# Output projection, second norm and expert choice of the first batch as pieces beside the last attention iteration, with hand-placed memory

## What was changed

The blocks of attention, the third stage and the experts become one block. The buffers get fixed addresses, so that those of the third stage lie in what attention's first batch, the projection weights and the normalised input leave free. In the last attention iteration, TensorE runs one piece after each of the units 8 to 29: both groups' output projections of the first batch (`op`), the transposes back (`ty`), the first group's transposes for the logits (`th`) and its logits (`lg`). All of these use the one PSUM bank of the projections. ScalarE empties them ahead of the next unit's work, and VectorE adds, norms and chooses experts there. What is left of the four groups (`AFTER`, `stage_after`) follows behind attention in a fixed order and over three banks. Stores and loads move accordingly, and each store of a group gets its own semaphore.

```diff
--- before.py
+++ after.py
...
+        HOME = -(-nc.sbuf_base // 64) * 64
+
+        def at(offset, name, shape, dt=F32):
+
+            return nc.alloc_sbuf_tensor_at(name, shape, dt, offset=HOME + offset)
+
+        KB = 1024
...
+        woT = at(0, "woT", [P, KD, D])
+        oT = [at((8 + 8 * u) * KB, f"oT{u}", [P, KD, GN]) for u in range(2)]
+        xs = [at(o * KB, f"xs{u}", [P, GT, D]) for u, o in enumerate((24, 38))]
+        gw = at(32 * KB, "gw", [P, KD, E])
+        yT = at(46 * KB, "yT", [P, KD, GN])
+        h2 = at(54 * KB, "h2", [P, GT, D])
+        h2T = at(62 * KB, "h2T", [P, KD, GN])
+        hot = at(70 * KB, "hot", [P, GT, TOPK * E]).rearrange("p t (k e) -> p t k e", e=E)
...
+        BESIDE = {}
+        for n in range(4):
+            BESIDE[8 + n] = ("op", 0, n)
+            BESIDE[12 + n] = ("ty", 0, n)
+            BESIDE[16 + n] = ("op", 1, n)
+            BESIDE[21 + n] = ("th", 0, n)
+            BESIDE[26 + n] = ("ty", 1, n)
+        BESIDE[25] = ("lg", 0, 0)
+
+        def four(kind, it):
+            return [(kind, it, n) for n in range(4)]
+
+        AFTER = [("pos", 0, 0), *four("th", 1), ("lg", 1, 0), *four("op", 2), ("pos", 1, 0), *four("ty", 2),
+                 *four("op", 3), *four("th", 2), *four("ty", 3), ("lg", 2, 0), ("pos", 2, 0), *four("th", 3),
+                 ("lg", 3, 0), ("pos", 3, 0)]
+        AFTER_BANKS = (7, 4, 5)
+        bank_of, one_before, in_bank = {}, {}, {}
+        for n, key in enumerate([BESIDE[u] for u in sorted(BESIDE)] + AFTER):
+            bank_of[key] = P_BANK if n < len(BESIDE) else AFTER_BANKS[(n - len(BESIDE)) % len(AFTER_BANKS)]
+            one_before[key] = in_bank.get(bank_of[key])
+            in_bank[bank_of[key]] = key
...
+                def beside_last():
+
+                    sp.wait_ge(p_ready, ALL_P)
+                    sp.dma_start(woT[:, :, :], wo).then_inc(wo_in, 16)
+                    load_x(0)
+                    sp.wait_ge(o_stored[0], DSTART + 16 * NG)
+                    load_oT(0)
+                    load_oT(1)
+                    sp.dma_start(gw[:, :, :], gatew).then_inc(w3_in, 16)
+                    sp.wait_ge(s_ready, LAST_IT * NU)
+                    load_x(1)
+                    store_x1(0)
+                    store_h2(0)
+                    sp.wait_ge(out_base[0], 16)
+                    load_x(2)
+                    store_x1(1)
...
+                    if last:
+                        beside_last()
...
+                sp.wait_ge(y_mm, 2 * KD)
+                load_oT(2)
+                load_weights(sp, wbuf[0], shgu[0], shd[0], sh_in)
+                load_oT(3)
+                store_h2(1)
+                sp.wait_ge(out_base[1], 16)
+                load_x(3)
+                sp.wait_ge(sh_lo, len(PIECES_OF_W))
+                load_weights(sp, wbuf[0], shgu[1], shd[1], sh_in)
+                store_x1(2)
+                store_h2(2)
+                store_x1(3)
+                store_h2(3)
+                sp.wait_ge(sh_lo, len(PIECES_OF_W) * HALVES)
+                load_weights(sp, wbuf[0], wgu[0], wd[0], w_in[0])
...
+                def piece(key):
+
+                    kind, it, n = key
+                    bank = bank_of[key]
+                    if one_before[key] is not None:
+                        wait_emptied(one_before[key])
+                    elif bank == P_BANK:
+                        for q in (NP - 2, NP - 1):
+                            pe.wait_ge(p_free[q % 2], emptied(LAST_IT, q))
+                    else:
+                        m = max(m for m in range(len(uses)) if BANKS[m % 2] == bank)
+                        pe.wait_ge(t_free[m % 2], START + use_no(LAST_IT, m) + 1)
+                    if kind == "op":
+                        if n == 0:
+                            pe.wait_ge(wo_in, 16)
+                            pe.wait_ge(oT_in[it % 2], (it // 2 + 1) * 16)
+                        for k in range(KD):
+                            last = nc.tensor.matmul(psum[:, bank, :], woT[:, k, n * P:(n + 1) * P], oT[it % 2][:, k, :],
+                                                    start=(k == 0), stop=(k == KD - 1))
+                        last.then_inc(y_mm, 1)
+                    elif kind == "ty":
+                        pe.wait_ge(y_out, it * KD + KD)
+                        for j in range(KD):
+                            last = nc.tensor.transpose(psum[:, bank, j * P:(j + 1) * P], yT[:, j, n * P:(n + 1) * P],
+                                                       ident[:, :])
+                        last.then_inc(yt_mm, 1)
...
+                        if last and n in BESIDE:
+                            piece(BESIDE[n])
...
-                pe.wait_ge(wo_in, 16)
-                pe.wait_ge(bg_ready, 1)
-                output_projection(0)
-                turn_y(0)
-                output_projection(1)
-                for it in range(NGRP):
-                    turn_h(it)
-                    turn_y(it + 1)
-                    logits(it)
-                    output_projection(it + 2)
-                    positions(it)
+                for key in AFTER:
+                    piece(key)
...
-                pe.wait_ge(pos_read, NGRP)
-                pe.wait_ge(h2_out, 16 * NGRP)
+                pe.wait_ge(o_done, START + (LAST_IT + 1) * TB)
...
-                act.wait_ge(bg_ready, 1)
-                keep_y(0)
-                deviation(0)
-                keep_y(1)
-                round_shared(0)
-                for it in range(NGRP):
...
+                def beside(n):
+
+                    if n == 9:
+                        act.wait_ge(bg_ready, 1)
+                    kind, it, j = BESIDE.get(n - 1, (None, 0, 0))
+                    if kind == "op":
+                        keep_y(it, j)
+                    elif kind == "th":
+                        keep_h(it, j)
+                    if n == 17:
+                        deviation(0)
+                    elif n == 27:
+                        exp_logits(0)
+
+                def stage_after():
+                    deviation(1)
                     for k in range(KD):
-                        nc.scalar.copy(h2T[:, k, :], psum[:, T_BANKS + k, :]).then_inc(h2t_out, 1)
-                    deviation(it + 1)
-                    act.wait_ge(r_sub, it + 1)
-                    nc.scalar.activation(lexp[:, :, :], lsub, ACT.Exp).then_inc(r_exp, 1)
-                    keep_y(it + 2)
-                    if it + 1 < HALVES:
-                        round_shared(it + 1)
+                        keep_h(1, k)
+                    exp_logits(1)
+                    for j in range(KD):
+                        keep_y(2, j)
+                    round_shared(0)
+                    keep_y(3, 0)
+                    keep_y(3, 1)
+                    deviation(2)
+                    keep_y(3, 2)
+                    keep_y(3, 3)
+                    for k in range(KD):
+                        keep_h(2, k)
+                    round_shared(1)
+                    deviation(3)
+                    exp_logits(2)
+                    for k in range(KD):
+                        keep_h(3, k)
+                    exp_logits(3)
...
-                for b in range(B):
-                    i_ = nc.vector.tensor_tensor(boga[:, :, b], boT[:, :], modT[:, GA, :, b], ALU.mult)
-                nc.vector.memset(carry[:, :], 0.0)
-                nc.vector.memset(carry_bf[:, :], 0.0).then_inc(bg_ready, 1)
-                dve.wait_ge(bg_ready, 1)
-                nc.vector.tensor_copy(slot_tok[:, E:NI], tile_tok[:, :]).then_inc(tok_ready, 1)
-                add_and_measure(0)
-                normalize(0)
-                rest_of_shared(0)
-                for it in range(NGRP):
-                    add_and_measure(it + 1)
-                    pick(it)
-                    normalize(it + 1)
-                    place(it)
-                    if it + 1 < HALVES:
-                        rest_of_shared(it + 1)
+                def beside(n):
+
+                    if n == 8:
+                        for b in range(B):
+                            i_ = nc.vector.tensor_tensor(boga[:, :, b], boT[:, :], modT[:, GA, :, b], ALU.mult)
+                        nc.vector.memset(carry[:, :], 0.0)
+                        nc.vector.memset(carry_bf[:, :], 0.0).then_inc(bg_ready, 1)
+                        dve.wait_ge(bg_ready, 1)
+                    kind, it, t = BESIDE.get(n - 1, (None, 0, 0))
+                    if kind == "ty":
+                        add(it, t)
+                    if 17 <= n < 21:
+                        normalize(0, n - 17)
+                    if n == 26:
+                        pick(0, [0])
+                    elif 28 <= n:
+                        pick(0, [n - 27])
+
+                def stage_after():
+                    for t in range(GT):
+                        normalize(1, t)
+                    place(0)
+                    pick(1)
+                    place(1)
```

(155 more changed lines are left out.)

707 lines of the change are left out of this document (321 added, 386 removed).

## The program it belongs to

```python
def _L0_attn_ref(x, w_qkv, b_qkv, w_out, b_out):      # 16 heads of 32
    ...
    scores = jnp.einsum('bhqd,bhkd->bhqk', q, k) / math.sqrt(Hd)
    attn = jax.nn.softmax(scores + causal[None, None], axis=-1)
    out = jnp.einsum('bhqk,bhkd->bhqd', attn, v)
    out = jnp.transpose(out, (0, 2, 1, 3)).reshape(B, S, D)
    return jnp.einsum('bsd,ed->bse', out, w_out) + b_out

def _L0_ffn_ref(...):                      # 64 experts, top 6, capacity 128
    logits = x.astype(jnp.float32) @ gate_w.astype(jnp.float32).T
    scores = jax.nn.softmax(logits, axis=-1)
    topk_w, topk_idx = jax.lax.top_k(scores, TOP_K)
    ...
    pos = jnp.arange(T * TOP_K) - starts[eid_s]   # place within its expert
    valid = pos < CAP
    ...
    g = jax.nn.silu(jnp.einsum('ech,ehf->ecf', buf, w_gate))
    u = jnp.einsum('ech,ehf->ecf', buf, w_up)
    d = jnp.einsum('ecf,efh->ech', g * u, w_down)
    ...
    y = jnp.einsum('tkh,tk->th', out_exp.reshape(T, TOP_K, H), topk_w)
    gs = jax.nn.silu(hidden_states @ sh_gate.T)
    us = hidden_states @ sh_up.T
    return y + gs * us @ sh_down.T

x = L0_attn_x                              # 2 x 1024 x 512
...
h = _layernorm(x, axis=-1) * (1 + ca) + sa
x = x + ga * _L0_attn_ref(h, ...)
h = _layernorm(x, axis=-1) * (1 + cb) + sb
x = x + gb * _L0_ffn_ref(h, ...)
return x
```

## The kernel as it stood

| what | value |
|---|---|
| median of 3 runs | 1537.49 us (1533.83 to 1539.16) |
| the profiled execution's own time | 1534.38 us |
| its span in the trace | 1532.6 us |
| TensorE (PE) busy | 1371.2 us, 89% of the span |
| VectorE (DVE) busy | 835.1 us, 54% |
| ScalarE (ACT) busy | 598.4 us, 39% |
| GpSimd (POOL) busy | 376.6 us, 25% |
| mean granted TensorE clock | 0.956 of full speed |

### Its profile

One profiled execution on the slowest core, in us unless ns is written; L12 is line 12 of the kernel. 1 busy time (PEld: TensorE's weight loads), 2 busy tenths in 40 slices (PEclk: granted clock), 3 DMA queues, 4 the chain that ended last, 5 costly groups with the idle time before them and its releaser, 6 DMA issues.

```text
span 1532.6 us, 25397 instructions
## 1 busy us (share of the span) xinstructions
PE 1371.2 (89%) x8884; PEld 963.4 (63%) x8884; DVE 835.1 (54%) x1669; ACT 598.4 (39%) x1313; POOL 376.6 (25%) x332
## 2 busy tenths in 40 slices
PE   5789989998999998778329999999999999999997
PEld 3346555665656566345329676767777677676776
DVE  4337555564656567278722365455554555455462
ACT  2246556564656667142101333333232322323321
POOL 0110101001010100007775223323233232333331
PEclk9989999999999999898559999999999999999999
DMA  7443414141432400654141698898987989889752
GB/s 302 101 106 79 98 44 111 36 111 44 104 77 62 111 16 8 258 194 141 56 141 30 188 311 256 240 328 247 307 264 234 336 246 298 271 249 314 234 147 28
DMA packets 83432, 257.88 MB, mean 168 GB/s; under 512 B 14176, under 2 KB 14560, under 8 KB 73952
## 3 DMA queue, kind: packets, MB, share of 16 engines
q1 hardware_dynamic: 61840, 212.77, 42.2%
q0 software_dynamic: 21456, 43.35, 13.4%
HBM read 186.99 MB, written 33.98 MB: 144 GB/s over the span
## 4 chain that ended last, share of the span: by engine, by line
PE 28%; DMA 17%; DVE 7%; issue 4%; POOL 2%; ACT 1%; POOLq 0%; DVEq 0%; SPq 0%; ACTq 0%
DMA out<-arena,slot_tok 9%; PE psum L1186 8%; PE psum L1226 8%; PE psum L1191 8%; DMA xe<-h_dram,slot_tok 6%; PE psum L1106 2%; PE psum L1175 1%; POOL slot_dram L1061 1%; PE psum L1205 1%; POOL out L1087 1%; DMA out<-arena 1%; DVE arena L1514 1%; DVE x_mod L1382 1%; DVE arena L1363 1%; DVE arena L1386 1%
## 5 line engine op out<-in xcount | busy, mean ns | idle before, releaser
L1186 PE MATMUL psum<-wbuf,arena 128*128 128x352 f32 x1024 | 325.5, 461 | 0.0
L751 DVE TENSOR_REDUCE arena<-psum 128x1 f32<-128x128 f32 (+7 forms) x256 | 192.1, 753 | 151.0 <-PE psum L639 148.4
L1186 PEld LDWEIGHTS psum<-wbuf,arena 128*128 128x128 f32 x1024 | 189.7, 190 | 87.7 <-issue 0.9
L712 ACT ACTIVATE arena<-psum,arena 128x128 f32<-128x128 f32 (+7 forms) x256 | 190.0, 742 | 114.0 <-DVE arena L751 110.3
L1323 ACT ACTIVATE arena<-psum 128x352 f32<-128x352 f32 x96 | 44.6, 465 | 464.9 <-PE psum L1186 316.2
L1492 DVE TENSOR_TENSOR guT_lo<-psum,guT_hi 128x256 fp32r<-128x256 f32 x192 | 59.3, 351 | 293.9 <-ACT guT_hi L1315 293.9
L1087 POOL DMA_INDIRECT out<-arena,slot_tok x64 | 107.8, 1684 | 365.7 <-DMA out<-arena,slot_tok 234.6
L622 PE MATMUL psum<-hT,wg 128*128 128x512 f32 x384 | 186.6, 614 | 9.6 <-PEq L181 7.7
L649 PE MATMUL psum<-ident,arena 128*128 128x128 f32 x1152 | 174.5, 277 | 2.5 <-ACT arena L529 1.9
L637 PE MATMUL psum<-ks,qs 128*128 128x512 f32 (+3 forms) x384 | 152.4, 455 | 15.6 <-issue 6.7
L1061 POOL DMA_INDIRECT slot_dram<-entry,dest_u x96 | 98.8, 1029 | 199.8 <-DVEq L103 171.0
(11 more groups left out here) (156 smaller groups left out, 2182.6 us busy)
## 6 DMA issues: line engine op xcount, KB each, us to landing
wbuf<-wgu SPq DMA_DIRECT2D x64, 1408.0 KB, 7.4
wbuf<-wd SPq DMA_DIRECT2D x64, 512.0 KB, 8.3
qs<-arena SPq DMA_DIRECT2D x124, 128.0 KB, 2.4
ks<-arena SPq DMA_DIRECT2D x124, 128.0 KB, 2.3
wbuf<-wd SPq DMA_DIRECT2D x64, 192.0 KB, 10.8
arena<-wmod SPq DMA_DIRECT2D x6, 1024.0 KB, 12.9
xs<-x SPq DMA_DIRECT2D x2, 2048.0 KB, 14.4
oT_dram<-arena SPq DMA_DIRECT2D x8, 512.0 KB, 2.9
```

The costliest lines, as they stand in the source:

```text
L712: nc.scalar.activation(prob[:, n % 4, 0:w], s_bank(n)[:, 0:w], ACT.Exp, bias=low[:, i % 2, h:h + 1], scale=-1.0, accum_out=den[:, i % 2, h ...
L751: nc.vector.tensor_reduce(low[:, i % 2, h:h + 1], s_bank(n)[:, 0:(i + 1) * P], AX_X, ALU.min)\
L1186: last = nc.tensor.matmul(psum[:, 2 + up, 0:F], xeT[m % 2][:, k, :], gu_of(wbuf[e % WB])[:, k, cols], start=(k == 0), stop=(k == KD - 1))
```

## On the chip

Change in run time: +0.67%.

The kernel became slower: 1547.40 us, the median of four runs (1545.16 to 1548.55), against 1537.03 us for four runs of the kernel before, ratio 1.0067, 95% interval [1.0046, 1.0089]. The profiled execution after has a span of 1543.1 us, 10.5 us more than the one before.

The account below looks back on a forecast made before the run. The prediction took TensorE to bound the last attention iteration and a chain of loads, projections, VectorE's norm and choice, then GpSimd's scatter to bound the stage behind: 1537 - 50 + 37 = 1524 us, between 1508 and 1539.

Parts of the forecast that it names:

- two waits and a rounding: Behind attention: rounding rest of the first shared weight and two waits for projections still there, put at 13 us.
- the iteration 37 us longer: Last attention iteration: 36 us of added TensorE work, little of its 4.5 us idle usable, makes it 37 us longer.
- the stage behind shrinks by 50 us: Behind attention: the third scatter starts about 90 us after it instead of 140, shrinking the stage by 50 us.
- The forecast's 754.9 us: Behind attention in the kernel before: end of the third group's choice, closing VectorE's repeated pattern from 662.52 us.
- The stated way to be wrong: Last attention iteration: VectorE's adds, norm and choice stall every unit; 60 us longer, 1547 us; chance of slower 0.15.

## Review

### Why the prediction was wrong

The prediction was 1524 us, faster; the kernel takes 1547.4 us against 1537.0. The forecast added a last attention iteration that is 37 us longer to a stage behind it that is 50 us shorter.

**The main cause.** The change puts work beside a stage that has no room for it. TensorE was busy 51.45 of 56.70 us in the last attention iteration. With the pieces, TensorE's busy time in it grew by 43.4 us and its idle time by 15.3 us, so that the iteration took 58.7 us more. The stretch behind attention, up to the end of the third group's place, became only 47.7 us shorter. The same can be said of TensorE's idle time alone, since its work is the same in both kernels: over both stretches together TensorE was busy 151.75 us before and 153.21 us after, and idle 50.2 and 59.8 us. Behind attention its idle time fell only from 45.0 to 39.3 us: the wait of 11.4 us for the projection weight went away, but TensorE's waits for VectorE grew from 18.1 to 37.3 us. In the iteration its idle time rose from 5.3 to 20.6 us. With all pieces moved behind attention and the rest of the change kept, the kernel took 1539.53 us. That is 3.5 us more than the kernel before run beside it, where the changed kernel took 10.4 us more, so the pieces cost 6.9 us. With the order of the kernel before behind attention they cost 8.5 us (1538.42 against 1529.88 us). These differences, and those of the order below, are uncertain by some 4 us.

**A second cause of like size.** The change also reorders what follows attention: the second group's transposes, logits and choice come ahead of the third group's projection. Without the pieces, VectorE does the same work up to the third place in either order (99.8 and 99.2 us) and waits more in the new one: 6.2 us for the second group's logits and 4.5 us for positions that stand behind the third group's projection. There, turning only the order back gave 8.0 us (from 3.5 us above the kernel before to 4.5 us below it, each run beside its own runs of that kernel), and the third scatter began 9.5 us earlier. With the pieces beside attention it gave 6.3 us (from 10.4 to 4.1 us above), but the third scatter began only 5.2 us earlier, since GpSimd was still busy with the second one. In that trace another 3.2 us came from a shorter gather behind the scatter. The prediction took the order for harmless: it allowed 13 us for two waits and a rounding, and had no price for the order itself.

**What the change does bring.** One block and operands loaded ahead of attention's end start the first projection at 609 instead of 622 us when no pieces lie beside attention. With the old order and no pieces beside, the kernel took 1529.88 us, 0.4% less than before (0.9960, interval [0.9938, 0.9981]). By the first shared tile of the traces the three parts add up: 5.5 us earlier from this, 9.4 us later from the order, 8.7 us later from the pieces, 12.6 us later in all. At the start of the third scatter the first part is larger, 9.0 us (759.89 to 750.85 us): the gather behind it then took 6.74 us instead of 3.57. How much of it the early loads give, and how much the one block, was not separated. The expert stage behind took 2.2 us less in that execution.

**The step that failed: "the iteration 37 us longer".** It was 58.7 us. The work was put at 36 us. It measured 42.6 us: 30.8 us of projection instead of 29.3, and 11.8 us of transposes and logits instead of 7. Idle time of TensorE was put at about 1 us without a row for it, and grew by 15.3 us. That is the larger miss. Two places hold 16 of the 20.6 us of idle time. Between 560 and 580 us TensorE was idle for 8.1 us, 5.6 us of it in waiting for the operands: five loads of 1 MB each were issued from 562.0 to 566.7 us, and the needed one took 9.21 us. Between 649 and 667 us TensorE was idle for 8.0 us: VectorE served adds and the choice ahead of the copies that TensorE's next transposes need. TensorE's granted clock was 0.68 of full speed in that stretch. With the choice taken out of those units, attention ended 8.1 us earlier, half of it from idle time and most of the other half from a higher clock (0.97 instead of 0.91 over the iteration); the third place ended as late as in the changed kernel.

**The step that held, in part by luck: the stage behind shrinks by 50 us.** It shrank by 47.7 us up to the end of the third place, and by 49.5 us up to the start of the third scatter (148.2 to 98.7 us). But the order of the work, for which the forecast had no price, is in that number. With the pieces beside attention and the old order behind it, the stretch to the third place took 87.5 us where the kernel before took 145.3, a fall of 57.8 us; 4.9 us of that is VectorE's work that goes behind the third place there. To the third scatter it was 91.9 us, a fall of 56.3 us. The forecast's 754.9 us, which it called the end of the third group's choice, lies in that group's place, which ended at 757.0 us; its sum depends little on this. The scatter's pace did not change: a median of 977 ns for an issue, 978 before.

**The stated way to be wrong** was that VectorE's adds, norm and choice stall every unit, which would make the iteration 60 us longer and the kernel 1547 us. Both numbers came out (58.7 and 1547.4 us), but the reason holds only in part. With three quarters of the projection pieces' matmuls left out, 20.0 us less TensorE work, attention ended 15.1 us earlier while VectorE's work stayed the same (65.87 us busy against 65.95). That is one run, with other numbers in the first batch's output. With the 43.4 of 58.7 us by which TensorE's busy time grew, it says that most of the lengthening is TensorE's own work; VectorE's queue holds it up mainly in the last units. How the 15.3 us of idle time divide beyond the operands and the last units was not isolated.

The Trainium skill (Perfetto Trace Analysis, section Optimization Strategy) says that where the most contended engine changes between regimes, interleaving the regimes may improve performance. Here it did not: the interleaved pieces cost 6.9 and 8.5 us, since the receiving stage was bound by the very engine whose work was moved. The same page of the Trainium skill (section Matmuls) advises that independent matmul groups rotate through different PSUM banks, so that emptying one overlaps the next group. No run here shows what a bank more or less is worth: with no pieces beside attention and the old order, TensorE's transposes rotate through three banks and waited 7.3 us for VectorE's adds to empty them; in the kernel before they had four and waited 10.8 us for ScalarE to empty them.

### What to carry to other kernels

Work moved beside another stage is free only to the extent that the engine it runs on is idle there: 5 us of idle TensorE cannot take 43 us. For work that only changes its place on the busiest engine, add up that engine's idle time in both stages, before and after; the gain is what this sum loses, and here it grew by 9.5 us. When a change moves work and also reorders the rest, price the order by itself: here it cost about as much as the move, and without both, what is left of the change made the kernel 0.4% faster. When work on one engine ends earlier, look for the next limit: with the old order and the pieces beside attention, the third scatter waited 4.4 us for GpSimd to finish the second.

### What the runs showed of the hardware

TensorE's granted clock fell after stretches in which it stood idle, and work then took longer. In the changed kernel TensorE stood 5.6 us for the operand of the first projection piece. From 570 to 576 us it was busy for 1.96 us, and its granted clock was 0.50 of full speed, the lower of its two levels of 1.2 and 2.4 GHz. The first piece took 5.08 us at a mean clock of 0.72, the second 3.71 us at 1.00. The wait for the operand is not the only thing that does this: with the operand loaded earlier TensorE waited 0.6 us for it, but the clock was at 0.50 from 566 to 572 us, and the first piece took 5.81 us at a mean of 0.63. Up to 564 us TensorE's busy time was the same in both kernels (1.57 us between 561 and 564 us); why the clock fell 4 us earlier in one of them is not shown.

The gather of the first shared tile took 6.59 us in the changed kernel and 3.37 us in the kernel with pieces beside and the old order, for the same rows. The windows view from the issue of that gather to its landing, first the changed kernel:

```profile
800.40:807.00 6.60, 0.00 (x0) 0.00 (x0) 0.00 (x0) 0.00 (x0) 5.20 (x5) 0.50 1.03 345
```

```profile
795.60:799.00 3.40, 0.00 (x0) 0.00 (x0) 0.00 (x0) 0.00 (x0) 2.79 (x3) 0.50 0.50 125
```

In the first, the loads of the next two experts' weights, issued from 791.5 us, still filled the DMA engines (share 1.03); in the second they were issued from 782.8 us, and the share was 0.50. The other traces agree: where the loads were issued 8.9 us ahead of the gather, in six kernels, it took 6.07 to 6.74 us; where they were issued 12.8 and 13.7 us ahead, 3.37 and 3.57 us. Some 3 us of a chain can hang on when an unrelated load is let go.
